# Moving the second half of each FP4 weight piece from its own attention step to the one after

### Which function is being tuned?

```python
x = x + _L0_xattn_ref(_layernorm(x), ctx_1024, Wq, bq, Wk, bk, Wv, bv, Wo, bo)
x = x + _L0_ffn_ref(_layernorm(x), W1, b1, quantum_phases, weights_real, weights_imag, W2, b2)
x = x + _L1_xattn_ref(ctx_1024, _layernorm(x), mask, W_kv, b_kv, W_q, b_q, W_o, b_o)
x = x + _L1_ffn_ref(_layernorm(x), w_gate, w_up, w_down)

def fp4_quant_dequant(x):          # used on activations and on w_gate, w_up, w_down
    xb = x.reshape(shape[:-1] + (shape[-1] // BLOCK, BLOCK))
    scale = jnp.max(jnp.abs(xb), axis=-1, keepdims=True) / 6.0
    scale = jnp.maximum(scale, jnp.float32(1e-12))
    xn = xb / scale
    idx = jnp.searchsorted(_MID, jnp.abs(xn))
    q = _GRID[idx] * jnp.sign(xn) * scale
    return q.reshape(shape)
```

### What was edited?

VectorE's power passes and GpSimd's rounding passes of a piece are issued one step later. On VectorE they stand between the last subtraction (L523) and the statistics of the next tile (L577) of that even step; on GpSimd they stay at the end of the step. Nothing is added or removed, and the order of the parts of one piece is the same.

```diff
@@ -563,6 +563,8 @@
                         row_max(i, u, 3)
                         shift(i, u, 2)
                         shift(i, u, 3)
+                    if piece_of(i - 1) is not None:
+                        w4_powers(nc, dve, g, piece_of(i - 1), piece_of(i - 1) % 2)
                     if piece_of(i) is not None:
                         if piece_of(i) == 0:
                             dve.wait_ge(g["in_w4"], 16)
@@ -602,9 +604,6 @@
                     if tail and i == T:
                         for n in range(2, tail.LOWS):
                             weight_low(n)
-                    if piece_of(i) is not None:
-                        w4_powers(nc, dve, g, piece_of(i), piece_of(i) % 2)
-
                 if tail:
                     tail_begin, tail_pads, tail_step, weight_low = tail.vector(dve)
                     tail_begin()
@@ -681,8 +680,8 @@
                             pool.wait_ge(context.bias_done, l + 1)
                         nc.gpsimd.tensor_tensor(x[:, t - 1, :], x[:, t - 1, :], rows[:, ROW, :], ALU.add
                                                 ).then_inc(bias_added, 1)
-                    if piece_of(i) is not None:
-                        w4_rounding(nc, pool, g, piece_of(i), piece_of(i) % 2)
+                    if piece_of(i - 1) is not None:
+                        w4_rounding(nc, pool, g, piece_of(i - 1), piece_of(i - 1) % 2)
```

### What did one profiled run look like?

How to read it: one execution, slowest core, us unless ns; L and a number is a source line. 1 busy time by engine, 2 the same in 40 slices (tenths; PEclk the granted TensorE clock), 3 DMA queues, 4 the chain that set the end, 5 groups by cost and what they waited for, 6 DMA issues and landing times.

```text
span 976.2 us, 20302 instructions
## 1 busy us (share of the span) xinstructions
PE 915.6 (94%) x7332; PEld 813.9 (83%) x7332; DVE 774.8 (79%) x2108; ACT 483.0 (49%) x1019; POOL 461.4 (47%) x663
## 2 busy tenths in 40 slices
PE   6999999999589999998899999999979999999996
PEld 4888998898479999997689889888867888888885
DVE  5799999998376776764779889899868988988873
ACT  2453434344188888886344334343444444444432
POOL 2233343332266667654123233334147777777762
PEclk9799999999799999999899999999999999999998
DMA  9120000000000000000100000000000000000000
GB/s 339 40 99 2 2 2 1 2 2 1 1 1 1 2 1 1 1 2 9 45 2 2 2 2 2 1 2 2 1 1 1 22 23 22 1 23 22 22 23 22
DMA packets 6084, 18.32 MB, mean 19 GB/s; under 512 B 865, under 2 KB 2785, under 8 KB 5473
## 3 DMA queue, kind: packets, MB, share of 16 engines
q1 hardware_dynamic: 5264, 16.52, 4.4%
q10 hardware_dynamic: 720, 0.50, 0.2%
HBM read 12.83 MB, written 4.19 MB: 17 GB/s over the span
## 4 chain that ended last, share of the span: by engine, by line
PE 34%; DVE 6%; POOL 6%; ACT 4%; issue 2%; POOLq 0%; DVEq 0%; ACTq 0%
PE a_psO L876 7%; PE f_psGU L1523 6%; PE f_psY L1543 5%; PE a_psQ L809 3%; PE a_psT L848 3%; PE a_psS L792 3%; POOL f_hval L1392 2%; POOL f_hres L1398 2%; PE a_psS L785 2%; ACT a_qTs L730 2%; ACT a_prob L723 1%; PE a_psQ L801 1%; PE f_psA L1565 1%; DVE f_hpow L1274 1%; DVE f_hid L1289 1%
## 5 line engine op out<-in xcount | busy, mean ns | idle before, releaser
L876 PE MATMUL a_psO<-vblk,a_prob 128*128 128x51 f32 (+1 forms) x1280 | 150.2, 273 | 0.0
L876 PEld LDWEIGHTS a_psO<-vblk,a_prob 128*128 128x128 f32 x1280 | 149.8, 194 | 0.0
L1523 PE MATMUL f_psGU<-wgu,f_xTs 128*128 128x512 f32 (+1 forms) x576 | 140.1, 388 | 3.1 <-ACT f_silu L1473 3.1
L515 DVE TENSOR_REDUCE a_mx<-a_psS 128x4 f32<-128x308 f32 x256 | 115.2, 471 | 18.2 <-PE a_psS L792 16.7
L712 ACT COPY a_xTs<-a_psQ 128x256 f32<-128x256 f32 x64 | 23.8, 372 | 207.1 <-PE a_psQ L801 207.1
L723 ACT ACTIVATE a_prob<-a_psT 128x512 f32<-128x512 f32 (+1 forms) x192 | 101.0, 526 | 40.7 <-PE a_psT L848 39.2
L1523 PEld LDWEIGHTS f_psGU<-wgu,f_xTs 128*128 128x128 f32 x576 | 102.9, 190 | 18.0 <-DVE f_xTs L1268 3.4
L848 PE MATMUL a_psT<-ident,a_shifted 128*128 128x128 f32 x640 | 106.3, 281 | 10.8 <-ACT a_prob L723 7.9
L523 DVE TENSOR_TENSOR a_shifted<-a_psS,a_mx 128x308 f32<-128x308 f32 x256 | 114.7, 469 | 0.0
L1105 PEld LDWEIGHTS s_psY<-w,s_hid 128*128 128x128 f32 x768 | 100.6, 189 | 9.2 <-POOL s_hid L1021 3.7
L1105 PE MATMUL s_psY<-w,s_hid 128*128 128x256 f32 x768 | 102.6, 283 | 2.8 <-POOL s_hid L1021 2.8
(11 more groups left out here) (158 smaller groups left out, 1861.5 us busy)
## 6 DMA issues: line engine op xcount, KB each, us to landing
out_x<-x SPq DMA_DIRECT2D x8, 512.0 KB, 2.6
x<-in_x SPq DMA_DIRECT2D x3, 1024.0 KB, 13.5
w<-in_w SPq DMA_DIRECT2D x1, 2304.0 KB, 9.5
w<-in_w SPq DMA_DIRECT2D x2, 1024.0 KB, 17.8
a_mask<-in_mask SPq DMA_DIRECT2D x4, 308.0 KB, 3.9
wat<-in_att SPq DMA_DIRECT2D x1, 1024.0 KB, 20.9
x<-in_x SPq DMA_DIRECT2D x1, 768.0 KB, 9.8
wat<-in_att SPq DMA_DIRECT2D x2, 256.0 KB, 5.4
```

The source lines that it names most:

```text
L515: nc.vector.tensor_reduce(mx[:, u, j * BH:(j + 1) * BH], psS[j][:, 0:BH * KV].rearrange("p (h k) -> p h k", k=KV), AX.X, ALU.max).then_inc ...
L876: mm = nc.tensor.matmul(psO[:, CH[c] * VW:(CH[c] + n) * VW], prob[:, v, c * P:(c + 1) * P], vblk[:, t // R, c * NJ * VW:(c * NJ + n) * VW] ...
L1523: mm = nc.tensor.matmul(psGU[:, n0:n1], xTs[:, u, a, k * P:(k + 1) * P], wgu[:, b, k, n0:n1], start=(n == 0), stop=(n == len(TERMS) - 1))
```

### What were the times without the change?

| what | value |
|---|---|
| time, median of 3 runs | 977.97 us (977.33 to 979.08) |
| the profiled execution | 977.99 us, span 976.2 us |
| TensorE busy (matmul) | 915.6 us, 94% of the span |
| VectorE busy | 774.8 us, 79% |
| ScalarE busy | 483.0 us, 49% |
| GpSimd busy | 461.4 us, 47% |
| mean granted TensorE clock | 0.977 |
| first attention, steps with pieces (67 to 222 us) | TensorE 150.50, VectorE 142.87 of 155.00 us |
| second attention, steps with pieces (520 to 676 us) | TensorE 154.52, VectorE 139.13 of 156.00 us |

### What happened to the run time?

About level: a run takes 0.49% less time than it did.

The changed kernel takes 973.13 us (median of 14 runs) against 978.0 us before (14 runs): a ratio of 0.9951, 95% interval 0.9929 to 0.9973, or 4.8 us less of 978 (2.6 to 6.9). The profiled execution has a span of 972.6 us, against 976.2 us.

The account below looks back on a forecast made before the run. The prediction took TensorE to set the first attention's pace, except once per piece, when VectorE's late output stalls it. Twelve steps at 0.42 us give 5.0 us; 977.97 - 5.1 = 972.9 us, range 971.8 to 975.4 us.

Parts of the forecast that it names:

- main term: First attention: the even step after each piece falls from 7.04 to about 6.62 us, 12 times, 5.0 us in all.
- The wait and the passes both counted: First attention, ahead of the reciprocal: the change removes 0.24 us of wait for GpSimd and 0.47 us of passes, 0.71 us.
- GpSimd's passes fed nothing on the path: GpSimd's passes for a piece feed nothing before the last layer; no gain or loss was counted for them.
- The gap: End of the first attention's even step: VectorE idles 0.55 us for TensorE's output product; 0.47 us of passes nearly fill it.
- The rival of the forecast: Inserted passes delay query residual and normalisation, holding TensorE's scores some 0.2 us in 24 even steps; near 980 us; slower: 0.03.
- The term for the second attention: Second attention: TensorE waits for the output only twice, 0.5 us in all, so nothing counted beyond about 0.2 us.
- The forecast of 5.1 us: Whole kernel: 977.97 - 5.1 = 972.9 us, with 5.0 us of it from the first attention.

### Why was the prediction right in its main term, and where a smaller term missed?

**The cause.** The kernel got 4.8 us faster (ratio 0.9951, interval 0.9929 to 0.9973; 973.13 after 978.0 us) because VectorE's two power passes, and the wait for GpSimd in front of them, no longer stand ahead of the softmax reciprocal on which TensorE's next transposition depends. Once per piece this had stretched a step of the first attention from 6.62 to 7.04 us. In both traces of the changed kernel all its steps from tile 6 on take 6.61 to 6.63 us, and this attention takes 165.48 and 165.50 us from tile 6 to tile 31, where it took 170.64 us.

**The sum for the first attention held.** Forecast were 0.42 us in each of 12 steps, 5.0 us; the trace shows 5.16 us. It came out because the size was read from the starts of two neighbouring steps of equal work. The idle time on the matmul's row would have said less: 3.4 us in 12 waits, 0.28 us each, while each step was longer by 0.43 us. The weight loads ahead of those matmuls had waited 6.3 us, 0.53 each, which is too much. Neither record of idle time gives the loss; the step does.

**The wait and the passes both counted, as forecast.** With the wait for GpSimd taken away and the passes left ahead of the reciprocal, the step took 6.85 us, between 7.04 and 6.62, the attention 168.16 us, and the kernel 974.14 us (ratio 0.9974, interval 0.9949 to 0.9999). Before, without the wait, and with the change the reciprocal starts 0.78, 0.59 and 0.10 us after TensorE's scores, and the step takes 7.04, 6.85 and 6.62 us. From 0.78 to 0.59 the step gives back the 0.19 us in full; from there on only 0.23 of the 0.49 us. So, as an estimate, the reciprocal may come about 0.78 - 0.42 = 0.36 us after the scores before it costs anything, and with the change it has 0.26 us to spare. The forecast put the delay at 0.24 + 0.47 = 0.71 us and the gain at 0.42, and left open why they differ: the reciprocal came 0.68 us earlier relative to the scores, and the last 0.26 us of that bought nothing.

**GpSimd's passes fed nothing on the path, as forecast.** With its rounding moved alone the kernel took 977.79 us (ratio 1.0006, interval 0.9982 to 1.0031), and the first attention 170.60 us from tile 6 to tile 31.

**The gap was large enough, as forecast.** In the step that takes the passes in, VectorE had idled 0.55 us; now its residual ends at 143.04 us and the reciprocal starts at 143.18. The rival of the forecast, that passes in front of the query residual would hold up TensorE's scores, didn't come about: the query residual ends 0.74 us before those scores start (1.16 us before the change).

**The term for the second attention was too small.** The forecast counted 0.1 to 0.2 us there, since TensorE waited for the normalised output only twice. It was 0.83 us (201.24 to 200.41 us from tile 3 to tile 31), and with the change made in the second attention alone 0.78 us. The two waits were 0.27 and 0.25 us on the matmul's row, but the two steps took 7.59 and 7.55 us instead of 7.16. The step of the forecast that failed was to size this term by those waits, having sized the first by whole steps. Also missed was why just these two steps: at the last two pieces VectorE takes the first statistics of the last layer in the same place, 0.56 us (662.18 to 662.74). With them the reciprocal came 0.81 and 0.79 us after the scores, and the steps were 0.43 and 0.39 us longer. With the wait alone taken away it came 0.62 and 0.61 us after them, and they were 0.24 and 0.21 us longer. That is 0.38 to 0.40 us of delay that costs nothing, close to the 0.36 us of the first attention. In the other steps after a piece TensorE first adds the mask, 0.65 us ahead of the scores, and the reciprocal came only 0.22 us after the scores.

**The whole.** The steps gave 5.16 + 0.83 = 5.99 us in one trace and 5.14 + 0.77 = 5.91 us in the other; the runs show 4.8 us (2.6 to 6.9) and, for a second set of runs of the changed kernel, a ratio of 0.9945 (0.9918 to 0.9973). The forecast of 5.1 us is inside, and so is 6.0; which is nearer the runs can't tell. That the forecast, which was short by some 0.7 us in the second attention, lies within 0.3 us of the measured 4.8 us is partly luck. The two spans of the changed kernel, 972.6 and 972.7 us, are only 3.6 and 3.5 us below the 976.2 us of before, since the traces also differ by +2.4 us each (3.6 against 5.99, 3.5 against 5.91) in stretches whose work didn't change. The largest of these in the first trace, the start of the second attention, was 28.22 us in one trace of the changed kernel, 26.21 in the other and 26.19 before. That is the granted clock: 0.50 (1.2 GHz) from 486 to 492 us in the one, 1.00 (2.4 GHz) there in both of the others, where it had been at 0.50 earlier (472 to 476 us before the change, 470 to 474 us in the other trace). The end of the first attention, up to the next layer, is left open: it took 22.60 and 22.36 us with the change, 21.93 us before, and 22.58 us with GpSimd's rounding moved alone, so that up to 0.7 us there may be a price of moving the rounding. The Trainium skill, "TensorE: Matmul & The Clock Gate", section "Part 1: The HAM clock gate", says that the point at which the clock rises, once matmuls run, varies from run to run for the same kernel. These traces show that a fall in the middle of a kernel varies too: 28.22 against 26.21 us for one program.

### What carries over to other kernels?

When two engines run a pipeline in program order, look at what stands between the arrival of an input and the first instruction that the other engine waits for; side work there costs its full time beyond the slack (0.19 us of delay was 0.19 us of step), and the same work in a lighter step, ahead of an output that has time to spare, can cost nothing. Size such a stall by the distance between the starts of equal steps, in every stage, not by the idle time recorded on one row: 0.28 us recorded were 0.43 us, and 0.52 us in two waits were 0.83 us. Such steps can be compared once each delay is counted from the same instruction, here from the scores: 0.78 us cost 0.42 us in one attention and 0.81 us cost 0.43 us in the other. For an effect of half a per cent, add up the stretches that hold the changed work, trace by trace; here they repeated within 0.06 us, where whole spans differed by microseconds.

### What did the runs show of the hardware?

The first power pass, VectorE on 128x192 32-bit elements from and to SBUF, took 246 ns with GpSimd idle (the changed kernel) and 260 ns where it began beside a GpSimd operation on one column (the kernel before); the second pass took 260 ns in both cases, so this difference need not come from GpSimd. With the wait taken away and the passes left in place the first pass took 0.40 us in the 22 cases in which it began while GpSimd multiplied the piece by its scales (128x192, 0.28 us of it left), and 0.68 and 0.67 us in the two in which it began while GpSimd added the bias to x (128x256, 0.56 and 0.55 us left). In both kinds it ended 0.12 us after GpSimd's instruction. The rows of the first pass in the changed kernel and in the one without the wait:

```profile
L411 DVE TENSOR_SCALAR w4pow<-w4val x24: 246/246/247, 74.6 to 679.7; 128x192 int32<-128x192 int32 x24
```

```profile
L411 DVE TENSOR_SCALAR w4pow<-w4val x24: 395/402/677, 81.7 to 691.0; 128x192 int32<-128x192 int32 x24
```

and one of the two long ones with GpSimd's instruction:

```profile
228.74 0.73 POOL L682 TENSOR_TENSOR x<-x,rows 128x256 f32<-128x256 f32 x1 [4.51 <-DVE a_xhat L538]
...
228.91 0.68 DVE L411 TENSOR_SCALAR w4pow<-w4val 128x192 int32<-128x192 int32 x1
```

The Trainium skill, "GPSIMD Engine Reference", section "Key points", says that GpSimd shares its SBUF interfaces with VectorE and names contention with some kinds of VectorE instruction; these rows agree in direction, 0.14 to 0.16 us a pass beside the product, though no run here isolates the mechanism. So taking away the wait for the scaled piece (0.24 us of idle time) gave only 0.19 us of the step: the pass started 0.32 us earlier and ran 0.14 us longer.
